# Layer two's expert stage: weight splits chunk by chunk, an earlier normalisation, moved transposes, scan steps at tile boundaries

**Trace summary.** One profiled execution on the slowest core, in us unless ns is written; L12 is line 12 of the kernel. 1 busy time (PEld: TensorE's weight loads), 2 busy tenths in 40 slices (PEclk: granted clock), 3 DMA queues, 4 the chain that ended last, 5 costly groups with the idle time before them and its releaser, 6 DMA issues. The chain is left out here.

```text
span 4755.0 us, 79873 instructions
## 1 busy us (share of the span) xinstructions
PE 4184.6 (88%) x28828; PEld 3312.2 (70%) x28828; DVE 2750.1 (58%) x5151; ACT 1982.0 (42%) x3702; POOL 1685.4 (35%) x1323
## 2 busy tenths in 40 slices
PE   6702999999999999969999999999996899999995
PEld 6602989889898889945655565656564777777774
DVE  4475333443334344436766676666663588888886
ACT  2202444544444454424444444444443444444441
POOL 1101444443444444333333333333331223333333
PEclk9999999999999999989999999999997899999998
DMA  6631232332323222210000000000001434444433
GB/s 205 210 150 57 41 65 41 63 54 48 62 46 62 48 55 44 36 37 19 24 24 23 24 23 23 24 23 23 23 19 62 108 93 97 108 107 100 95 71 40
DMA packets 251713, 294.54 MB, mean 62 GB/s; under 512 B 21344, under 2 KB 226400, under 8 KB 247264
## 3 DMA queue, kind: packets, MB, share of 16 engines
q0 software_dynamic: 85760, 117.74, 14.7%
q1 hardware_dynamic: 140000, 138.26, 9.2%
q10 hardware_dynamic: 25600, 33.56, 2.1%
HBM read 155.15 MB, written 134.35 MB: 61 GB/s over the span
## 5 line engine op out<-in xcount | busy, mean ns | idle before, releaser
L586 DVE TENSOR_TENSOR e_hTl<-e_hf,e_hTh 128x512 fp32r<-128x512 f32 x512 | 355.3, 694 | 795.7 <-ACT e_hTh L528 794.2
L1051 POOL TENSOR_TENSOR a_mix<-a_tmp,a_h 128x512 f32<-128x512 f32 x320 | 394.1, 1252 | 814.8 <-DVE a_tmp L1110 654.2
L447 POOL DMA_INDIRECT acc_d<-e_y,e_sids x256 | 404.5, 1580 | 715.7 <-DVE e_y L602 670.9
L527 ACT ACTIVATE e_hf<-ps_heads,e_b 128x512 f32<-128x512 f32 x512 | 356.1, 696 | 693.8 <-PE ps_heads L674 679.0
L674 PE MATMUL ps<-e_w2h,e_hTh 128*128 128x256 f32 x2048 | 580.1, 283 | 0.0
L674 PE MATMUL ps<-e_w2h,e_hTl 128*128 128x256 f32 x2048 | 576.5, 281 | 0.0
L674 PE MATMUL ps<-e_w2l,e_hTh 128*128 128x256 f32 x2048 | 571.3, 279 | 0.0
L674 PE MATMUL ps_heads<-e_xTh,e_w1h 128*128 128x512 f32 x1024 | 419.8, 410 | 27.4 <-issue 23.5
L674 PE MATMUL ps_heads<-e_xTh,e_w1l 128*128 128x512 f32 x1024 | 407.8, 398 | 0.0
L674 PE MATMUL ps_heads<-e_xTl,e_w1h 128*128 128x512 f32 x1024 | 407.7, 398 | 0.0
L674 PEld LDWEIGHTS ps<-e_w2h,e_hTh 128*128 128x128 f32 x2048 | 385.0, 188 | 19.8
(11 more groups left out here) (295 smaller groups left out, 9444.1 us busy)
## 6 DMA issues: line engine op xcount, KB each, us to landing
r_x<-in_L_attn_hidden_states SPq DMA_DIRECT2D x32, 512.0 KB
xn_d<-r_xn ACTq DMA_DIRECT2D x32, 512.0 KB, 3.2
xnT_d<-r_xT ACTq DMA_DIRECT2D x32, 512.0 KB, 3.5
acc_d<-r_zeros POOLq DMA_DIRECT2D x16, 1024.0 KB, 21.1
e_w<-in_L_ffn_w SPq DMA_DIRECT2D x16, 1024.0 KB
s_d<-a_s SPq DMA_DIRECT2D x32, 512.0 KB, 2.9
f_a<-acc_d SPq DMA_DIRECT2D x32, 512.0 KB, 3.8
f_x<-s_d SPq DMA_DIRECT2D x32, 512.0 KB, 5.2
```

What stands on the lines that cost most here:

```text
L447: pool.indirect_dma_start(acc_d, bass.IndirectOffsetOnAxis(ap=sids[:, GT * q + t:GT * q + t + 1], axis=0), ys[r][:, t, :], None, compute_o ...
L527: nc.scalar.activation(hf[m % 2][:], ps[2 + m % 2][:], ACT.Gelu, bias=b1s[:, m:m + 1])
L586: nc.vector.tensor_tensor(hT[q % 2][1][:, m, :], hf[m % 2][:], hT[q % 2][0][:, m, :].bitcast(F32), ALU.subtract).then_inc(h_sb, 1)
L1051: nc.gpsimd.tensor_tensor(mix[n][:, m, :].rearrange("p (c t) -> p c t", c=GT), tmp[i % 2][:].rearrange("p (c t) -> p c t", c=GT), h[q % 2] ...
```

**Old kernel.**

| what | value |
|---|---|
| time, median of 3 runs | 4757.16 us (4753.58 to 4759.05) |
| profiled execution | 4756.55 us, span 4755.0 us |
| PE busy | 4184.6 us (88%) |
| DVE busy | 2750.1 us (58%) |
| ACT busy | 1982.0 us (42%) |
| POOL busy | 1685.4 us (35%) |
| first and last low part of a transposed tile (f_xTl) | at 3698.7 and 4656.0 us |

**Reference program.**

```python
xn = _layernorm(x)                                   # x: (16, 1024, 256)
# recurrence: M = [1/S, -alpha/steps, steps/S, 1-alpha], F from B_mat and xn
_, xs = jax.lax.associative_scan(_binary_operator, (M_exp, F_mat), axis=1)
s = C(ys)[..., 0] - C(ys)[..., 1] + xn * D_vec
# ffn: 8 experts, expert e takes time steps 128e .. 128e+127 of every sequence
h = silu(einsum('becd,edf->becf', xn, w1)) * einsum('becd,edf->becf', xn, w3)   # f = 704
g = silu(einsum('becf,efd->becd', h, w2))
x = x + s * g
```

**Change tried.** The splits of w1 and w3 go column chunk by column chunk into the loop of the tile q = 3, with the last chunk after the next tile's turn; those of w2 go in two halves into chunks 0 and 2 of the tile q = 0. TensorE waits for each up chunk of a fresh expert by itself. Statistics, centring, normalisation, `mix` and `gated` come one chunk (the normalisation two) sooner. The next tile's transposes stand ahead of the last up product. The scan steps are dealt out anew, with three or four of them behind the low part of the next tile's input. GpSimd does the next tile's `rstd` ahead of its gate product.

```diff
-        SPREAD = {QB - 1: (2, 2, 2, 2, 1, 1), 0: (2, 2, 2, 2, 1, 2), 1: (2, 2, 2, 2, 1, 1), 2: (2, 2, 2, 2, 1, 1)}
+        SPREAD = {QB - 1: (1, 1, 1, 0, 0, 0, 3), 0: (1, 1, 1, 1, 1, 0, 3), 1: (2, 2, 1, 1, 1, 1, 4),
+                  2: (2, 2, 2, 2, 2, 1, 4)}
+        W2_PARTS = 2
+        HALF = FC // W2_PARTS
...
# GpSimd, tile
                 skip(i, k, first)
+                if ending < AHEAD:
+                    deviation(PAIR * i + k + 1)
                 if not ending:
                     gate_in(i, k + AHEAD)
-                if ending < AHEAD:
-                    deviation(PAIR * i + k + 1)
...
# VectorE
-            def split_up(j):
-                dve.wait_ge(up_high, 2 * j + 2)
-                low(w1p[1][:], w1s[:], w1p[0][:])
-                low(w3p[1][:], w3s[:], w3p[0][:]).then_inc(up_split, 1)
+            def split_up(j, m):
+                dve.wait_ge(up_high, FC * j + m + 1)
+                cols = slice(m * P, (m + 1) * P)
+                done = low(w1p[1][:, :, cols], w1s[:, :, cols], w1p[0][:, :, cols])
+                if m < FC - 1:
+                    done = low(w3p[1][:, :, cols], w3s[:, :, cols], w3p[0][:, :, cols])
+                done.then_inc(up_split, 1)
...
# VectorE, tile
-                if q == 0:
-                    split_down(j)
                 for m in range(FC):
                     multiply(g, m)
+                    if m == 2 and not last:
+                        centre(g + 1)
+                    if m and q == QB - 1 and not last:
+                        split_up(j + 1, m - 1)
                     scans = (j, r) if q == QB - 1 else (j - 1, 1 - r) if not first or k >= QB else None
                     if scans:
                         scan_part(*scans, q, m, 0, 1)
                     low_h(g, m)
-                    if m == 2 and not last:
+                    if q == 0 and m % 2 == 0 and m < 2 * W2_PARTS:
+                        split_down(j, m // 2)
+                    if m == 1 and not last:
                         statistics(i, k + 1)
-                    if m == 3:
+                    if m == 2:
                         if not first or k >= LAG:
                             gated(g - LAG, (k - LAG) % PAIR)
-                        if not last:
-                            centre(g + 1)
                     if scans:
                         scan_part(*scans, q, m, 1, None)
                 if not last:
                     turn(g + 1)
                     if q == QB - 1:
-                        split_up(j + 1)
+                        split_up(j + 1, FC - 1)
+                if scans:
+                    scan_part(*scans, q, FC, 0, None)
...
# ScalarE, tile
                 drive(g, k)
-                if q == 0:
-                    split_down(j)
                 for m in range(FC):
                     gate(g, m, begin)
-                    if m == 4 and not last:
-                        normalise(i, k + 1)
+                    if q == 0 and m % 2 == 0 and m < 2 * W2_PARTS:
+                        split_down(j, m // 2)
                     high_h(g, m)
                     if m == 1 and not ending:
                         gate_in(i, k + AHEAD)
+                    if m == 2 and not last:
+                        normalise(i, k + 1)
+                    if q == QB - 1 and m < FC - 1 and not last:
+                        split_up(j + 1, m)
                 if not last:
                     turn(g + 1)
                     if q == QB - 1:
-                        split_up(j + 1)
+                        split_up(j + 1, FC - 1)
...
# TensorE, tile
                 drive(g)
-                if q == 0:
-                    pe.wait_ge(up_split, j + 2)
                 for m in range(FC):
-                    up(g, m, begin)
-                    if m == 2 and (not first or k >= LAG):
+                    up(g, m, begin, j + 1 if q == 0 else None)
+                    if m == 1 and (not first or k >= LAG):
                         mix(g - LAG, (k - LAG) % PAIR, 2 * i + (k - LAG) // QB, g)
                     if m >= 2 and m < FC - 1:
                         if m == 2 and q == 0:
-                            pe.wait_ge(down_split, j + 2)
+                            pe.wait_ge(down_split, W2_PARTS * j + W2_PARTS + 1)
                         down(g, m - 2, begin)
-                if not last:
-                    turn(g + 1, first, k + 1)
+                    if m == FC - 2 and not last:
+                        turn(g + 1, first, k + 1)
+                if q == 0:
+                    pe.wait_ge(down_split, W2_PARTS * j + 2 * W2_PARTS)
                 for m in range(FC - 3, FC):
                     down(g, m, begin)
```

More of the change, by code:

```diff
@@ L1632, in tile @@
                     if q == 0:
-                        sp.wait_ge(up_split, j + 1)
+                        sp.wait_ge(up_split, FC * j + FC)
                         sp.sem_inc(spare, 1)
@@ L1640, in tile @@
                         sp.dma_start(w3s[:], w3j[:, :, 0:FF - REST]).then_inc(up_in, 16)
-                        sp.wait_ge(down_split, j + 1)
+                        sp.wait_ge(down_split, W2_PARTS * j + W2_PARTS)
                         sp.sem_inc(spare, 1)
@@ L1662, in _ @@
             pool.sem_inc(prod, 3)
-            pool.sem_inc(up_split, 1)
-            pool.sem_inc(down_split, 1)
+            pool.sem_inc(up_split, FC)
+            pool.sem_inc(down_split, W2_PARTS)
             nc.gpsimd.memset(w2p[1][0:REST, FC - 1, :].bitcast(F32), 0.0).then_inc(padded, 1)
@@ L1806, in low_h, with split_down @@
                     low(hT[0][0:REST, m, :], ps[2 + m % 2][REST:P, :], hT[0][REST:P, m, :]).then_inc(h_sb, 1)
-            def split_up(j):
-                dve.wait_ge(up_high, 2 * j + 2)
-                low(w1p[1][:], w1s[:], w1p[0][:])
-                low(w3p[1][:], w3s[:], w3p[0][:]).then_inc(up_split, 1)
[L1813 to L1817, removed]
+            def split_up(j, m):
[5 more added lines that the diff above has]
+                done.then_inc(up_split, 1)
+            def split_down(j, n):
+                dve.wait_ge(down_high, W2_PARTS * j + n + 1)
+                if n == 0:
+                    low(w2p[1][:, 0:HALF, :], w2s[:, 0:HALF, :], w2p[0][:, 0:HALF, :]).then_inc(down_split, 1)
+                else:
+                    low(w2p[1][:, HALF:FC - 1, :], w2s[:, HALF:FC - 1, :], w2p[0][:, HALF:FC - 1, :])
+                    low(w2p[1][REST:P, FC - 1, :], w2s[REST:P, FC - 1, :], w2p[0][REST:P, FC - 1, :]
+                        ).then_inc(down_split, 1)
             def scan(j, r, s):
@@ L1901, in _ @@
             centre(0)
-            split_up(0)
+            for m in range(FC):
+                split_up(0, m)
             turn(0)
@@ L1946, in turn, with split_up, split_down @@
                 done.then_inc(xh_sb, 1)
-            def split_up(j):
+            def split_up(j, m):
                 act.wait_ge(up_in, 48 * j + 48)
-                nc.scalar.copy(w1p[0][:], w1s[:]).then_inc(up_high, 1)
-                nc.scalar.copy(w3p[0][:], w3s[:]).then_inc(up_high, 1)
-            def split_down(j):
+                cols = slice(m * P, (m + 1) * P)
+                done = nc.scalar.copy(w1p[0][:, :, cols], w1s[:, :, cols])
+                if m < FC - 1:
+                    done = nc.scalar.copy(w3p[0][:, :, cols], w3s[:, :, cols])
+                done.then_inc(up_high, 1)
+            def split_down(j, n):
                 act.wait_ge(down_in, 48 * j + 48)
-                nc.scalar.copy(w2p[0][:], w2s[:]).then_inc(down_high, 1)
+                part = slice(n * HALF, (n + 1) * HALF)
+                nc.scalar.copy(w2p[0][:, part, :], w2s[:, part, :]).then_inc(down_high, 1)
             def drive(g, k):
@@ L2044, in drive, with up @@
                         ).then_inc(drive_ps, 1)
-            def up(g, m, begin):
+            def up(g, m, begin, fresh):
                 n = FC * g + m
@@ L2050, in up @@
                         break
+                    if bank == 2 and fresh is not None:
+                        pe.wait_ge(up_split, FC * fresh + m + 1)
                     if not begin or m >= 2:
```

**Estimate beforehand.** The prediction expected TensorE to bound the two long tiles too. From 4757 us: - 88 (long tiles) + 22 (transposes) + 6 (tail) - 15 (waits for normalised input and start) = 4682 us, range 4655 to 4714.

**Outcome.** About level: a run takes 0.46% less time than it did.

| | before | after |
|---|---|---|
| time, median of 6 runs | 4757.97 us | 4736.87 us |
| range of the runs | 4753.58 to 4759.05 | 4728.03 to 4739.88 |
| ratio | | 0.9954, 95% interval 0.9941 to 0.9967 |

The account below looks back on a forecast made before the run.

Parts of the forecast that it names:

- the two long tiles of an expert: Tiles q = 3 and q = 0: both become TensorE-bound, winning 12.5 us at each of seven boundaries, 88 us.
- The idle 4.50 us: VectorE at each tile's start: scan steps fit into its 4.50 us of idle time; q = 3 goes from 10 to 6.
- the split would vanish under TensorE's products: Around q = 0: spreading the split under TensorE's products hides the 4.05 us PE wait for the whole split of w3.
- the term of 22 us: Transposes ahead of the last up product delay the next drive product: perhaps 0.7 us lost a tile, 22 us over 31 tiles.
- The tail: Last tile: 7 scan steps move behind it, partly offset by a quicker tile, so the tail grows by some 6 us.
- 15 us: Waits for the normalised input and the start of the kernel: 15 us less.
- The way to slower: Before each drive product: a new stall lowers the clock in every tile, 133 us lost, 4793 us with the tail; slower 0.04.

**Why the prediction was wrong.**

The prediction said that the two long tiles of an expert (q = 3 and q = 0) would become bound by TensorE like the other two, and that 12.5 us of the 14.6 us that they lost to the 27.0 us tiles would be won at each of seven boundaries between experts, 88 us. This is the step that failed. The loop of tiles won 32 us, and the whole kernel 21 us (4757.97 to 4736.87 us). VectorE stayed the limit: in four neighbouring tiles of the kernel after it is busy in 112.6 of 119.9 us. The mean periods from tile to tile went from 38.0, 27.2, 27.3 and 33.1 us (q = 0 to 3) to 32.0, 28.8, 29.3 and 30.7 us, 4.9 us less for an expert.

The main cause is that VectorE's time was counted as if GpSimd weren't there. While GpSimd runs one half of a product (1.27 us), a VectorE instruction with both inputs in SBUF stands still: a 128x16 scan instruction takes 1.35 us for 0.25 us, and f_shift, the four-column shift of the next tile's normalisation, 1.26 us for 0.15 us. GpSimd has three such products a tile: the gate product, the skip product with `D_vec`, and the final product.

Two controls price this. With the three products cut to one of 256 columns, so that this part of the result is left out, the kernel before takes 4683.5 us, 73 us less, nearly all of it in the two long tiles; the kernel after, cut likewise, takes 4667.5 us, 69 us less. So of the 16.5 us that the two long tiles of an expert lost to the others by the mean periods, 9.5 us (5.8 + 3.7) was contention with GpSimd. Dealing the scan steps out anew can't remove that: in the kernel after contention still costs 7.9 us an expert, now in all four tiles.

Only the other 7 us or so was work that could be spread. Without GpSimd's products the change does spread it, all tiles take about 28.0 us, and even so the two kernels stand only 16 us apart, because 28.0 us is 0.8 us more than the 27.2 us of the tiles that TensorE bound before. That is about what the moved transposes cost where TensorE is the limit (0.9 to 1.0 us); in the 28.0 us tiles they weren't put back by themselves. That the forecast of 4682 us lies near the 4667.5 us of the kernel without the products is no support for it: its starting point had the products in it.

VectorE's sums say the same. It was busy for 103.5 us of an expert before, which four tiles of 27.2 us (108.8 us) would hold. Once its steps lay beside GpSimd's products and the splits were cut up, the same work took 112.5 us, which they don't.

The Trainium skill, page "SBUF — State Buffer", section "SBUF: two separate sides", states that the port pair shared by VectorE and GpSimd is an exclusive lock held for the whole instruction, that the other side blocks fully, and that VectorE takes it with two SBUF inputs, against a GpSimd operation that reads SBUF. The trace agrees for the products: instructions with an operand in PSUM keep 0.69 us, and those with two SBUF inputs grow by up to about a product's half (1.1 us over their usual 0.25 or 0.15 us).

Point by point:

- The idle 4.50 us of VectorE at a tile's start were to take the scan steps. They were there, but GpSimd's skip product (2.54 us) lay mostly in them before: over the stage it stretched VectorE's instructions by 16 us, and by 42 us in the kernel after. With that product alone cut the kernel after takes 4714.9 us, 22 us less. The scan distribution put alone into the kernel before gives 4729.0 us: 3.4 and 5.0 us off q = 0 and q = 3, but 2.2 and 1.0 us on q = 1 and q = 2.
- That the split would vanish under TensorE's products: the 4.05 us wait is gone and the granted clock in the middle of the loop (3910 to 4560 us) went from 0.96 to 0.99. The 28.0 us tiles without GpSimd's products show that it fits there. With them the split's pieces meet products too (a column chunk of w1's low part takes 731 ns on average, 427 ns without them), in a tile that is full. The chunked splits weren't put back alone, so their share isn't priced.
- The transposes were to cost 0.7 us a tile, 22 us. The mechanism is right where TensorE is the limit: two tiles of the first expert went from 25.4 and 25.5 us to 26.4 us and back with the transposes put back. In the experts 3 to 8, where VectorE is the limit, putting them back changed a tile by at most 0.2 us. Putting them back took the kernel to 4725.9 us, 11 us less, but only 6.5 us of that is seen in the loop; the rest lies ahead of it, where nothing was changed. So the term of 22 us was too large for this kernel.
- The tail, from the last tile's drive copy to the end, was to grow by 6 us; it grew by 7.2 us (96.5 to 103.7 us).
- 15 us were to come from the waits for the normalised input and the start. Those waits of TensorE (34 us before, beside the 39 us at the start) are gone from the loop, but what they gave is part of the 32 us, and the loop starts 1.9 us later.
- The way to slower, a clock that falls in every tile, did not happen: with a stall of 0.2 to 0.5 us ahead of the drive product, and one of 1.1 to 1.4 us in three of the four tiles at 4238 to 4358 us, the granted clock there is 1.00.

What stays open: how much f_shift's stall costs by itself. It grew by 32 us in busy time over the loop (154 to 1160 ns, 32 times). Putting GpSimd's order back, with the centring and the normalisation one chunk later and the transposes back too, took it away and made the kernel 50 us slower than with the transposes put back alone; VectorE then waited 83 us for the silu that comes behind the later normalisation.

**What to carry to other kernels.**

Before work is moved into an engine's idle time, look at what the other engines do just then: here idle time of VectorE beside a GpSimd product was worth only what was left behind the product, except for instructions with an operand in PSUM. Count a full engine by its stretched durations, split into those that can be moved and those that come along; what looked like an excess of work in two tiles (16.5 us an expert by the mean periods, 38.0 + 33.1 - 2 x 27.3) was for 9.5 us waiting on GpSimd. A tile that is bound by another engine hides such stalls: before, VectorE's instructions were stretched by 2.5 to 2.6 us in each of the tiles q = 1 and q = 2 as well, and those tiles lost only 0.1 to 0.2 us by it. So spreading work evenly over all tiles also uses up the slack that hid them.

**What the runs showed of the hardware.**

- One GpSimd product half (half of a 128x1024 tile, 1.27 us) holds a VectorE instruction with two SBUF inputs for up to its whole length: 1.35 us for 0.25 us of work. Cutting the three products took 96 us off VectorE's busy time in the kernel before and 141 us in the kernel after. The Trainium skill, page "SBUF — State Buffer", section "SBUF: two separate sides", states such a lock.
- GpSimd's power on 128x4, 1.01 to 1.21 us long, did not hold VectorE. In the kernel after 25 VectorE instructions with two SBUF inputs, and 42 in the kernel before, lie wholly inside such a power, and each took its usual time (0.25, 0.35 or 0.45 us). The same section of the Trainium skill states that the lock is held for the whole instruction; these instructions don't bear it out. Spans on GpSimd are rough, so the VectorE durations are the firm part.
- Statistics on 128x256 in SBUF, with one input, took 0.41 us a piece in the kernel before and after alike.
